# The end of a decoder layer with 16 experts: how the parts of a token lie in memory, how they are fetched, and who adds them

## The chip, the cores and the metric

One NeuronCore of a Trainium2 chip. The time is device microseconds of one execution; given are the median of three runs and, for the profile, the span of one profiled execution on that core. Engines are named as in the profile: PE is TensorE (matmul), PEld its weight load, DVE VectorE, ACT ScalarE, POOL GpSimd, SP SyncE (which only issues transfers here). A "q" behind a name is that engine's own instruction queue.

## What is computed

A decoder layer on x of 32 sequences x 128 tokens x 128 values, in three residual steps, each followed by a layer norm: a state-space mixer, a cross-attention to 77 context rows, and a mixture of 16 experts of which each token takes four. Only the third step matters here (shortened from the reference):

```python
def ffn(x, keys, w1, b1, w2, b2, rw, rb):
    logits = -sum((x[:, :, None] - keys) ** 2) + x @ rw.T + rb
    topv, topi = jax.lax.top_k(logits, 4)
    w = jax.nn.softmax(topv, axis=-1)
    hidden = gelu(einsum('bld,efd->blef', x, w1) + b1)
    exp_out = einsum('blef,edf->bled', hidden, w2) + b2
    sel = take_along_axis(exp_out, topi[..., None], axis=2)
    return sum(w[..., None] * sel, axis=2)
x = _layernorm(x + ffn(x, ...))
```

## The kernel before

Each engine has a program of its own, written out by hand; semaphores are the only order between engines. There are three stages.

**Groups (0 to about 330 us).** Eight groups (`GROUPS`) of four sequences (`GT`), 512 tokens, run through mixer, attention and routing in a software pipeline. A group's normalised x2 [128 partitions, 4, 128] is stored by ScalarE to `x2_dram` (`row_high`, line 741). For each of a token's four experts GpSimd scatters a row (the token split in two float16 halves, its weight, and a number: where the result has to go) to `rows_dram`, sorted by expert (line 580). That number comes from the table `dst_of` (made at line 500, counted up at line 1056): place k x 4096 + token, so that `parts_dram` holds four planes of all tokens, and a token's four parts lie 2 MB apart.

**Experts (about 360 to 624 us).** 80 steps of 256 rows. SyncE gathers a step's rows (`load_rows`, line 440, eight buffers, each reused when the scatter of eight steps before has landed), TensorE multiplies, ScalarE and VectorE do the activation and its split, VectorE scales by the weight into one of four buffers `y_s`, and GpSimd scatters 2 x 128 rows of 512 B to `parts_dram` (`send_parts`, line 599; semaphores `parts_sent0` to `3`).

**End (624 us to the end).** Again eight groups f of 512 tokens, with two buffers p = f % 2 of everything. SyncE loads x2 (line 451) and four planes of parts (line 456, 256 KB each, 512 B in a row); `x2_back` lies behind the experts' buffers in the arena, so the first two groups' x2 can be loaded while the experts run; the parts' two buffers are refilled when the sum of two groups before is done (`sum`). GpSimd adds parts 2 and 3 (`pair_sum`, line 610). VectorE (`sum_parts`) adds x2 and part 0 (line 1211), part 1 (1214) and the pair sum (1217) into `total[p]`, then the moments of the four sequences (`moments_of`, lines 1222 and 1226). GpSimd makes 1 / sqrt(var + eps) (`inv_sqrt`: lines 549 and 551, an addition and a power). VectorE makes `neg_mean` (line 1234) of group f - 1 after the additions of group f. ScalarE normalises with four ACTIVATE (line 802, `norm_out`), signals `normed`, and stores the group (line 806). The first addition of group f waits until group f - 2 is normalised, since `total` has two buffers. TensorE does nothing in this stage. The loops over f are hardware loops (`Fori`), on SyncE, GpSimd, ScalarE and VectorE.

`conv_hi` and `conv_lo` hold the mixer's weights, [128, 4, 512] words each; TensorE uses them in the groups' stage only.

## Time and profile before

| | |
|---|---|
| median of three runs | 682.69 us (681.09 to 683.46) |
| the profiled execution, its own time | 683.18 us |
| its span | 681.3 us, 17490 instructions |
| busy over the span | PE 79%, DVE 68%, POOL 60%, ACT 52% |
| moved | 62.83 MB, of it 72498 of 82581 packets under 2 KB |
| costliest groups of instructions outside TensorE | scatters of parts (L599) 159.5 us, scatters of rows (L580) 131.0 us, both GpSimd |

The shares are means over three stages with different limits. The change is in the last stage, some 57 us long; what it is worth is read from that stage: which wait ends last there. Busy GpSimd or VectorE elsewhere says nothing on it.

### The profile page before, as it was taken

To read this page: it belongs to the slowest core of one execution; us is meant where nothing else is said; L and a number is where in the kernel's file an instruction comes from. 1 tells how busy PE (TensorE), PEld (TensorE's weight loads), DVE (VectorE), ACT (ScalarE), POOL (GpSimd) and SP (SyncE) were. 2 spreads that over 40 slices of the span, in tenths; PEclk is the share of its full clock that TensorE was granted. 3 is DMA by queue.
4 is the path that set the end of the run, shared out by engine and by line. 5 is a ranking of instruction groups with operands and counts; after the bars stand their busy time and mean duration, and the time that the engine had idled before them with its cause. 6 is when DMAs were issued, how large, how long until landed. Compare 5 with 4: busy or idle time off the path is not lost.

```text
span 681.3 us, 17490 instructions
## 1 busy us (share of the span) xinstructions
PE 537.7 (79%) x5099; PEld 472.2 (69%) x5100; DVE 466.2 (68%) x1217; ACT 356.8 (52%) x802; POOL 407.1 (60%) x438
## 2 busy tenths in 40 slices
PE   3999999899999999953208999999999999992000
PEld 3878888777777787742107889889899899892000
DVE  1855687687878787873815787787787787782675
ACT  0445565465656565632206667667667667670133
POOL 5233245768686868667762665665565566664564
PEclk9999999899999999975557999999999999997555
DMA  7021122323232322222583322232232223222894
GB/s 259 16 56 57 48 72 75 96 81 100 77 105 73 105 68 82 64 74 78 114 123 75 83 79 65 79 87 71 72 89 72 80 74 85 81 63 65 232 279 136
DMA packets 82581, 62.83 MB, mean 92 GB/s; under 512 B 14506, under 2 KB 72498, under 8 KB 82417
## 3 DMA queue, kind: packets, MB, share of 16 engines
q1 hardware_dynamic: 62498, 39.68, 21.7%
q0 software_dynamic: 9280, 17.08, 8.1%
q10 hardware_dynamic: 10768, 5.66, 3.4%
q8 instruction: 17, 0.28, 0.2%
q14 instruction: 18, 0.15, 0.1%
HBM read 38.99 MB, written 25.46 MB: 95 GB/s over the span
## 4 chain that ended last, share of the span: by engine, by line
PE 53%; DVE 13%; POOL 13%; issue 12%; DMA 5%; ACT 2%; SPq 1%; POOLq 0%; ACTq 0%; DVEq 0%
POOL rows_dram L580 9%; PE bank L1257 8%; PE bank L1258 8%; PE bank L1259 8%; PE bank L1504 6%; PE bank L1503 6%; PE bank L1505 5%; DMA arena<-parts_dram 3%; PE bank L1477 3%; POOL rstd L551 2%; PE bank L1265 2%; PE bank L1507 1%; PE bank L1349 1%; DMA arena<-in_xT_dram 1%; DVE x L966 1%
## 5 line engine op out<-in xcount | busy, mean ns | idle before, releaser
L599 POOL DMA_INDIRECT parts_dram<-arena x160 | 159.5, 997 | 109.6 <-issue 60.5
L776 ACT ACTIVATE arena<-bank,b_s 128x256 f32<-128x256 f32 x320 | 132.5, 465 | 73.1 <-DVE arena L1171 61.6
L580 POOL DMA_INDIRECT rows_dram<-rows,pos x128 | 131.0, 1023 | 60.4 <-issue 35.3
L1503 PE MATMUL bank<-w,arena 128*128 x640 | 122.9, 220 | 1.8 <-DVE arena L1171 1.8
L1504 PE MATMUL bank<-w,arena 128*128 x640 | 122.2, 220 | 0.0
L1505 PE MATMUL bank<-w,arena 128*128 x640 | 121.7, 219 | 0.0
L1257 PE MATMUL bank<-arena,w_hi 128*128 128x256 f16 x320 | 88.3, 276 | 0.4
L1259 PE MATMUL bank<-arena,w_hi 128*128 128x256 f16 x320 | 88.1, 275 | 0.0
L1258 PE MATMUL bank<-arena,w_lo 128*128 128x256 f16 x320 | 88.1, 275 | 0.0
L1180 DVE TENSOR_TENSOR arena<-bank,arena 128x256 f32<-128x256 f32 x80 | 33.9, 424 | 59.6 <-PE bank L1505 59.6
L1503 PEld LDWEIGHTS bank<-w,arena 128*128 128x128 f16 x640 | 62.5, 98 | 6.9 <-issue 4.4
L1504 PEld LDWEIGHTS bank<-w,arena 128*128 128x128 f16 x640 | 62.4, 98 | 3.0 <-issue 0.2
L1505 PEld LDWEIGHTS bank<-w,arena 128*128 128x128 f16 x640 | 62.7, 98 | 0.0
L1477 PE MATMUL bank<-ident,arena 128*128 128x128 f16 x320 | 31.7, 223 | 32.1 <-DMA arena<-rows_dram 27.6
L1163 DVE TENSOR_TENSOR arena<-arena 128x512 f16<-128x512 f32 x80 | 54.9, 686 | 0.8 <-ACT arena L782 0.8
L1257 PE MATMUL bank<-x_lo,conv_hi 128*128 128x512 f32 x128 | 54.6, 427 | 1.0 <-ACT arena L660 1.0
L1171 DVE TENSOR_TENSOR arena<-arena 128x512 f16<-128x512 f32 x80 | 54.4, 680 | 0.0
L1258 PE MATMUL bank<-x_hi,conv_lo 128*128 128x512 f32 x128 | 52.2, 408 | 0.0
L1259 PE MATMUL bank<-x_hi,conv_hi 128*128 128x512 f32 x128 | 51.9, 406 | 0.0
L782 ACT ACTIVATE arena<-arena 128x512 f16<-128x512 f32 x80 | 50.4, 630 | 2.8
L1157 DVE COPY arena<-bank 128x512 f16<-128x512 f16 x80 | 33.4, 417 | 20.1 <-PE bank L1477 20.0
L657 ACT ACTIVATE arena<-bank,convb_half 128x512 f32<-128x512 f32 x32 | 22.0, 688 | 47.8 <-PE bank L1259 45.2
(223 smaller groups left out, 1322.9 us busy)
## 6 DMA issues: line engine op xcount, KB each, us to landing
arena<-rows_dram SPq DMA_DIRECT2D x80, 130.0 KB, 2.3
arena<-parts_dram SPq DMA_DIRECT2D x32, 256.0 KB, 5.0
w_stage<-in_w1T_dram SPq DMA_DIRECT2D x16, 256.0 KB, 3.8
w_stage<-in_w2T_dram SPq DMA_DIRECT2D x16, 256.0 KB, 3.0
parts_dram<-arena POOLq DMA_INDIRECT x160
arena<-in_xT_dram SPq DMA_DIRECT2D x4, 512.0 KB, 6.9
xT_g<-in_xT_dram SPq DMA_DIRECT2D x8, 256.0 KB, 3.8
arena<-in_x_dram SPq DMA_DIRECT2D x8, 256.0 KB, 3.0
```

What stands on the lines that cost most here:

```text
L580: pool.indirect_dma_start(rows_dram, bass.IndirectOffsetOnAxis(ap=pos[p][:, n:n + 1], axis=0), rows[p][:, t, k, :], None).then_inc(sem(f"r ...
L599: pool.indirect_dma_start(parts_dram, bass.IndirectOffsetOnAxis(ap=dst, axis=0), y_s[b % Y_RING][:, i, :], None, bounds_check=limit, oob_i ...
L776: act.activation(hid[p][:, f, :], hb[:, (f % 2) * STEP:(f % 2 + 1) * STEP], ACT.Gelu, bias=b1_s[:, bass.ds(ex, 1), f:f + 1].rearrange("p e ...
L1163: v.tensor_tensor(h[:, 0:2, 1, :], wide[:, 0:2, :], h[:, 0:2, 0, :], ALU.subtract).then_inc(sem("hid_low"), 1)
L1171: v.tensor_tensor(h[:, 2:4, 1, :], wide[:, 2:4, :], h[:, 2:4, 0, :], ALU.subtract).then_inc(sem("hid_low"), 1)
L1257: mm(ps, lhi, rlo, start=start, stop=False)
L1258: mm(ps, llo, rhi, start=False, stop=False)
L1259: return mm(ps, lhi, rhi, start=False, stop=stop)
L1477: ins = nc.tensor.transpose(turn_ps[p][:, hl, i * P:(i + 1) * P], xg[b][:, i, hl * D // 2:(hl + 1) * D // 2].bitcast(F16), ident16[:, :])
L1503: mm(ps, h[:, f, 1, rows_of_i], w2[:, 0, :], start=(f == 0), stop=False)
L1504: mm(ps, h[:, f, 0, rows_of_i], w2[:, 1, :], start=False, stop=False)
L1505: ins = mm(ps, h[:, f, 0, rows_of_i], w2[:, 0, :], start=False, stop=(f == NF - 1))
```

## The change

Five things, all in the handing back of the experts' results.

- `dst_of` counts place = 16 x (partition of the group) + 4 x (sequence) + k within a group of 2048 places: a group's parts are one block of 1 MB in which each partition's sixteen rows of 512 B, 8 KB, lie side by side.
- One load of 1 MB per group takes the place of four of 256 KB; there are four buffers (`PART_BUFS`) instead of two, each with its own semaphore, so the first four loads wait for nothing but the scatters, and load f waits for the sum of group f - 4.
- x2 is stored with 2 KB per partition in a row, and read back into `conv_hi` and `conv_lo` in two loads of 1 MB (four groups each), issued behind the last gather of rows.
- The sum of parts 2 and 3 is made by TensorE: two products with the float32 identity into one of two banks, start on the first and stop on the second. VectorE's third addition reads the bank. GpSimd keeps the two instructions of the root.
- The hardware loops of the end are written out.

```diff
-        x2_dram = nc.dram_tensor("x2_dram", [SEQS, L, D], F32).ap()
+        x2_dram = nc.dram_tensor("x2_dram", [GROUPS, P, GT * D], F32).ap()
...
-        parts = [take(TOPK, GT * D) for _ in range(2)]
+        parts = [take(GT, TOPK, D) for _ in range(PART_BUFS)]
...
-        used["at"] = expert_words
-        x2_back = [take(GT, D) for _ in range(2)]
+        x2_back = [w[:, :, :].bitcast(F32).rearrange("p j (h c) -> p (j h) c", c=GT * D) for w in (conv_hi, conv_lo)]
...
+            sp.wait_ge(sem("counts"), 1)
             for p in range(2):
                 sp.wait_ge(sem(f"x2_stored{p}"), 16 * (GROUPS // 2))
-                load_x2(p, p)
+            for n in range(2):
+                sp.dma_start(x2_back[n], x2_dram[n * GROUPS // 2:(n + 1) * GROUPS // 2, :, :].rearrange("g p n -> p g n")
+                             ).then_inc(sem("x2_loaded"), 16)
             for q in range(Y_RING):
                 sp.wait_ge(sem(f"parts_sent{q}"), 16 * HALVES * (STEPS // Y_RING))
-            for p in range(2):
-                load_parts(p, p)
-            with sp.Fori(1, GROUPS // 2) as i:
-                for p in range(2):
-
-                    sp.wait_ge(sem("sum"), 3 * (2 * i + p - 1))
-                    load_x2(2 * i + p, p)
-                    load_parts(2 * i + p, p)
+            for f in range(GROUPS):
+                if f >= PART_BUFS:
+                    sp.wait_ge(sem("sum"), 3 * (f - PART_BUFS + 1))
+                sp.dma_start(parts[f % PART_BUFS].rearrange("p t k d -> p (t k d)"), parts_v[f, :, :]
+                             ).then_inc(sem(f"parts_loaded{f % PART_BUFS}"), 16)
...
-            pool.iota(dst_of[0][:, :], [[L, GT], [TOKENS, TOPK]], base=0, channel_multiplier=1,
+            pool.iota(dst_of[0][:, :], [[1, GT * TOPK]], base=0, channel_multiplier=GT * TOPK,
...
-            pair_sum(0, 0)
-            with pool.Fori(0, GROUPS // 2 - 1) as i:
-                for p in range(2):
-                    pair_sum(2 * i + p + 1, 1 - p)
-                    root(2 * i + p, p)
-            pair_sum(GROUPS - 1, 1)
-            for f in (GROUPS - 2, GROUPS - 1):
-                root(f, f % 2)
+            for f in range(GROUPS):
+                inv_sqrt(f % 2, mv[f % 2][:, :, 1], "mv2", f + 1, "rstd2", f + 1)
...
-                act.dma_start(x2_dram[bass.ds(GT * c, GT), :, :].rearrange("s l d -> l s d"), x2[p][:, :, :]
-                              ).then_inc(sem(f"x2_stored{p}"), 16)
+                act.dma_start(x2_dram[bass.ds(c, 1), :, :].rearrange("o p n -> (o p) n"),
+                              x2[p][:, :, :].rearrange("p t d -> p (t d)")).then_inc(sem(f"x2_stored{p}"), 16)
...
-                v.tensor_tensor(tot, x2_back[p].rearrange("p t d -> p (t d)"), parts[p][:, 0, :], ALU.add
-                                ).then_inc(sem("sum"), 1)
+                x2_f = x2_back[f // (GROUPS // 2)][:, f % (GROUPS // 2), :].rearrange("p (t d) -> p t d", t=GT)
+                v.tensor_tensor(tot, x2_f, part[:, :, 0, :], ALU.add).then_inc(sem("sum"), 1)
...
-                v.tensor_tensor(tot, tot, parts[p][:, 3, :], ALU.add).then_inc(sem("sum"), 1)
+                v.tensor_tensor(tot, tot, banks[f % 2][:, :].rearrange("p (t d) -> p t d", t=GT), ALU.add
+                                ).then_inc(sem("sum"), 1)
...
+            for f in range(GROUPS):
+                pe.wait_ge(sem(f"parts_loaded{f % PART_BUFS}"), 16 * (f // PART_BUFS + 1))
+                if f == 0:
+                    pe.wait_ge(sem("xgT"), STEPS)
+                if f >= 2:
+                    pe.wait_ge(sem("sum"), 3 * (f - 1))
+                for k in (2, 3):
+                    ins = mm(banks[f % 2][:, :].rearrange("p (t d) -> p t d", t=GT), ident[:, :],
+                             parts[f % PART_BUFS][:, :, k, :], start=(k == 2), stop=(k == 3))
+                ins.then_inc(sem("pair_sum"), 1)
```

SyncE's program at the end, before: behind the loop over the gathers (L440) stand x2 (L451) and parts (L456) of two groups, then a loop over the other six.

```order
L440 DMA arena<-rows_dram 128x2x130
L444 REGISTER_ALU
L444 COMPARE_AND_BRANCH
L451 DMA arena<-x_dram 128x4x128 [waits x2_stored0]
L451 DMA arena<-x_dram 128x4x128 [waits x2_stored1]
L456 DMA arena<-parts_dram 128x4x128 [waits parts_sent2,parts_sent3,parts_sent1,parts_sent0]
L456 DMA arena<-parts_dram 128x4x128 x7
L466 UNCONDITIONAL_BRANCH
L466 ISA
L451 ISA [waits sum]
L451 DMA arena<-x_dram 128x4x128
```

The same place after (L454 is x2, L461 parts):

```order
L440 DMA arena<-rows_dram 128x2x130
L444 REGISTER_ALU
L444 COMPARE_AND_BRANCH
L454 DMA conv_hi<-x_dram 128x4x512 [waits x2_stored1,x2_stored0,counts]
L454 DMA conv_lo<-x_dram 128x4x512
L461 DMA arena<-parts_dram 128x2048 [waits parts_sent2,parts_sent3,parts_sent1,parts_sent0]
L461 DMA arena<-parts_dram 128x2048 x3
L461 DMA arena<-parts_dram 128x2048 [waits sum] x4
L76 UNCONDITIONAL_BRANCH [waits stored1,stored0]
```

All of x2 now stands ahead of the wait for the scatters, four loads of parts instead of eight stand behind it without a further wait, and the rest is four loads in place of thirty transfers in a loop.

GpSimd's program at the end, before: from the end of the loop over the scatters, with the pair sum (L610) and the root (L549, L551).

```order
L603 COMPARE_AND_BRANCH
L610 TENSOR_TENSOR arena<-arena 128x512 [waits parts_loaded0]
L617 UNCONDITIONAL_BRANCH
L617 ISA
L610 TENSOR_TENSOR arena<-arena 128x512 [waits parts_loaded1]
L92 REGISTER_ALU
L549 TENSOR_TENSOR var_e<-mv,eps 128x4 [waits mv2]
L551 TENSOR_TENSOR rstd<-var_e,minus_half 128x4 [waits rstd2_e]
```

TensorE's program at the end, after: the last products of the experts (L1477 to L1479), then the pair sums (L1516), of which the first three groups are shown; before, its program ends with the experts.

```order
L1477 MATMUL bank<-w_16,arena 128x128 [waits hid_low]
L1478 MATMUL bank<-w_16,arena 128x128
L1479 MATMUL bank<-w_16,arena 128x128
L1516 MATMUL bank<-arena,ident 128x512 [waits xgT,parts_loaded0]
L1516 MATMUL bank<-arena,ident 128x512
L1516 MATMUL bank<-arena,ident 128x512 [waits parts_loaded1]
L1516 MATMUL bank<-arena,ident 128x512
L1516 MATMUL bank<-arena,ident 128x512 [waits sum,parts_loaded2]
```

The pair sum has moved from GpSimd, where it stood ahead of each root, to TensorE, where from group 2 on it waits for the sum of two groups before.

## Rows read from the trace of the kernel before

**Rows 1.** The page, share of the DMA engines in 40 slices (tenths).

```profile
DMA  7021122323232322222583322232232223222894
```

**Rows 2.** Stretches of the end: length, busy us by engine, granted clock, DMA share, GB/s.

```profile
630.00:632.00 2.00, 0.00 (x0) 0.00 (x0) 0.00 (x0) 0.00 (x0) 0.00 (x0) 0.50 1.00 291
...
652.00:658.00 6.00, 0.00 (x0) 0.00 (x0) 4.42 (x13) 1.68 (x5) 3.33 (x3) 0.50 1.04 304
```

**Rows 3.** The chain that ended last, 560 to 632: start us, us, what.

```profile
626.31 6.10 DMA arena<-parts_dram
```

**Rows 4.** SyncE's queue by time: start us, us, what it issued.

```profile
601.54 0.93 SPq L451 DMA_DIRECT2D arena<-x_dram  x2
624.59 6.96 SPq L456 DMA_DIRECT2D arena<-parts_dram  x8
```

**Rows 5.** Instructions of the end by time: start, us, engine, line, [idle before, releaser].

```profile
632.43 0.69 DVE L1211 TENSOR_TENSOR arena<-arena 128x512 f32<-128x512 f32 x1 [12.24 <-DMA arena<-parts_dram]
...
636.94 0.69 DVE L1211 TENSOR_TENSOR arena<-arena 128x512 f32<-128x512 f32 x1
...
642.64 0.69 DVE L1211 TENSOR_TENSOR arena<-arena 128x512 f32<-128x512 f32 x1 [1.80 <-DMA arena<-parts_dram]
...
649.65 1.46 POOL L551 TENSOR_TENSOR rstd<-var_e,minus_half 128x4 f32<-128x4 f32 x1
650.34 0.69 DVE L1217 TENSOR_TENSOR arena<-arena 128x512 f32<-128x512 f32 x1
...
653.64 1.26 POOL L610 TENSOR_TENSOR arena<-arena 128x512 f32<-128x512 f32 x1 [2.53 <-DMA arena<-parts_dram]
653.69 1.76 DVE L1211 TENSOR_TENSOR arena<-arena 128x512 f32<-128x512 f32 x1 [1.01 <-DMA arena<-parts_dram]
...
668.50 0.16 DVE L1234 SCALAR_TENSOR_TENSOR neg_mean<-mv,rstd 128x4 f32<-128x4 f32 x1 [0.35 <-POOL rstd L551]
668.61 0.87 DVE L1222 BATCH_NORM_STATS2 stats<-arena 128x6 f32<-128x128 f32 x4
668.70 1.65 ACT L802 ACTIVATE arena<-arena,neg_mean,rstd 128x128 f32<-128x128 f32 x4 [3.51 <-DVE neg_mean L1234]
669.64 0.38 DVE L1226 BATCH_NORM_AGGREGATE mv<-stats 128x2 f32<-128x6 f32 x4 [0.15 <-DVE stats L1222]
...
670.46 1.42 DVE L1211 TENSOR_TENSOR arena<-arena 128x512 f32<-128x512 f32 x1 [0.45 <-ACT arena L802]
...
676.55 0.16 DVE L1234 SCALAR_TENSOR_TENSOR neg_mean<-mv,rstd 128x4 f32<-128x4 f32 x1 [1.46 <-POOL rstd L551]
```

**Rows 6.** Transfers: a stretch of the start; issues with KB each and us to landing.

```profile
8.00:10.00 2.00, 0.00 (x0) 0.00 (x0) 0.00 (x0) 0.00 (x0) 1.68 (x5) 1.00 1.07 442
...
arena<-in_xT_dram SPq DMA_DIRECT2D x1, 512.0 KB, 5.6
...
w_stage<-in_w2T_dram SPq DMA_DIRECT2D x16, 256.0 KB, 3.0
```

**Rows 7.** Float32 operations: min/median/max ns of a row; by time; mean ns by shape.

```profile
L1399 PE MATMUL bank<-x1T_s,wq_s x16: 592/667/1050, 71.4 to 306.8; 128*128 128x512 f32 x16
...
242.96 1.10 PE L1399 MATMUL bank<-x1T_s,wq_s 128*128 128x512 f32 x2
...
L1259 PE MATMUL bank<-x_hi,conv_hi 128*128 128x512 f32 x128 | 51.9, 406 | 0.0
...
L947 DVE TENSOR_TENSOR arena<-bank,arena 128x512 f32<-128x512 f32 x16 | 10.9, 682 | 1.1 <-PE bank L1349 1.1
```

**Rows 8.** Late experts: a stretch; two steps' first sends; the last scatter's landing.

```profile
604.00:605.00 1.00, 1.00 (x22) 1.00 (x20) 0.58 (x2) 0.97 (x3) 0.69 (x2) 1.00 0.92 270
...
603.34 0.98 POOL L599 DMA_INDIRECT parts_dram<-arena  x1 [0.71 <-issue]
...
606.33 0.98 POOL L599 DMA_INDIRECT parts_dram<-arena  x1 [0.72 <-issue]
...
622.38 2.12 DMA parts_dram<-arena
```

More of the change, by code:

```diff
@@ L56 @@
 ROWS_RING, Y_RING, HID_RING = 8, 4, 4
+PART_BUFS = 4
 STEPS += -STEPS % ROWS_RING
@@ L605, in _ @@
                     send_parts(ROWS_RING * i + b, b)
-            def pair_sum(f, p):
-                pool.wait_ge(sem(f"parts_loaded{p}"), 8 * (TOPK + 1) * (f - p + 2))
-                pool.tensor_tensor(parts[p][:, 3, :], parts[p][:, 2, :], parts[p][:, 3, :], ALU.add
-                                   ).then_inc(sem("pair_sum"), 1)
-            def root(f, p):
-                inv_sqrt(p, mv[p][:, :, 1], "mv2", f + 1, "rstd2", f + 1)
-            pair_sum(0, 0)
-            with pool.Fori(0, GROUPS // 2 - 1) as i:
-                for p in range(2):
-                    pair_sum(2 * i + p + 1, 1 - p)
-                    root(2 * i + p, p)
-            pair_sum(GROUPS - 1, 1)
-            for f in (GROUPS - 2, GROUPS - 1):
-                root(f, f % 2)
+            for f in range(GROUPS):
+                inv_sqrt(f % 2, mv[f % 2][:, :, 1], "mv2", f + 1, "rstd2", f + 1)
         @block.scalar
@@ L807, in norm_out @@
                               ).then_inc(sem(f"stored{p}"), 16)
-            for f in range(2):
-                norm_out(f, f)
-            with act.Fori(1, GROUPS // 2) as i:
-                for p in range(2):
-                    norm_out(2 * i + p, p)
+            for f in range(GROUPS):
+                norm_out(f, f % 2)
         @block.vector
@@ L1055, in chosen @@
                                 ).then_inc(sem("row_dst"), 1)
-                v.tensor_scalar(dst_of[1 - p][:, :], dst_of[p][:, :], float(GTOK), None, ALU.add
+                v.tensor_scalar(dst_of[1 - p][:, :], dst_of[p][:, :], float(GTOK * TOPK), None, ALU.add
                                 ).then_inc(sem("dst_next"), 1)
@@ L1206, in sum_parts @@
             def sum_parts(f, p):
[L1207 to L1209 removed]
+                part, tot = parts[f % PART_BUFS], total[p]
+                dve.wait_ge(sem(f"parts_loaded{f % PART_BUFS}"), 16 * (f // PART_BUFS + 1))
+                if f >= 2:
                     dve.wait_ge(sem("normed"), f - 1)
[L1211 to L1212 removed]
+                if f == 0:
+                    dve.wait_ge(sem("x2_loaded"), 32)
+                x2_f = x2_back[f // (GROUPS // 2)][:, f % (GROUPS // 2), :].rearrange("p (t d) -> p t d", t=GT)
+                v.tensor_tensor(tot, x2_f, part[:, :, 0, :], ALU.add).then_inc(sem("sum"), 1)
                 dve.wait_ge(sem("sum"), 3 * f + 1)
[L1214 removed]
+                v.tensor_tensor(tot, tot, part[:, :, 1, :], ALU.add).then_inc(sem("sum"), 1)
                 dve.wait_ge(sem("pair_sum"), f + 1)
                 dve.wait_ge(sem("sum"), 3 * f + 2)
[L1217 removed]
+                v.tensor_tensor(tot, tot, banks[f % 2][:, :].rearrange("p (t d) -> p t d", t=GT), ALU.add
+                                ).then_inc(sem("sum"), 1)
             def moments_of(f, p):
@@ L1241, in summed @@
                 moments_of(f, p)
-            for f in range(4):
+            for f in range(GROUPS):
                 summed(f, f % 2)
-            with dve.Fori(2, GROUPS // 2) as i:
-                for p in range(2):
-                    summed(2 * i + p, p)
             neg_means(GROUPS - 1, (GROUPS - 1) % 2)
@@ L1532, in _ @@
                 down(j, j % ROWS_RING, ex[j - STEPS])
+            for f in range(GROUPS):
+                pe.wait_ge(sem(f"parts_loaded{f % PART_BUFS}"), 16 * (f // PART_BUFS + 1))
+                if f == 0:
+                    pe.wait_ge(sem("xgT"), STEPS)
+                if f >= 2:
+                    pe.wait_ge(sem("sum"), 3 * (f - 1))
[3 more added lines that the diff above has]
+                ins.then_inc(sem("pair_sum"), 1)
 _INS = ["x", "xT", "ctxT", "in_wT", "conv_w", "conv_b", "norm_w", "out_wT", "dt_bias", "a_log", "d_param",
```

13 lines of the change are left out of this document (1 added, 12 removed).

## Prediction

> **What bounds the kernel now.** I read the page's forty slices first, to find the stretch that the change touches. In the last slices the DMA engines are at 8 and 9 tenths [rows 1]. That is the end of the program: after the experts, eight groups of 512 tokens each fetch four weighted expert outputs per token ("parts") and x2, add them up and normalise. Next I read the table by stretches for the end [rows 2]: from 630 to 632 us the DMA engines are wholly busy at 291 GB/s while no compute engine works, and from 652 to 658 they are still at a share of 1.04 and 304 GB/s while VectorE is busy for 4.42 of 6 us. The chain of waits names what ended last: its longest piece in the end is a transfer of parts of 6.10 us [rows 3]. SyncE's queue shows why: x2 of two groups was fetched at 601.54, under the experts, but parts can only start at 624.59, when the last scatter has landed, and SyncE needs 6.96 us merely to issue the first eight loads [rows 4].
>
> So the end lasts from 624.59 to 681.3, 56.7 us. Three numbers describe it [rows 5]. VectorE's first addition begins at 632.43, 7.8 us after the first load was issued. The first addition of group 2 begins at 642.64 and that of group 7 at 670.46, so a group takes 27.82 / 5 = 5.56 us. From the start of group 7 to the end are 10.84 us.
>
> **The change part by part.** I rebuild these numbers in terms of the profiled execution (683.18 us with a span of 681.3).
>
> *Start of the first load.* The last scatter's landing frees it, and nothing before that moves: 624.59 stays.
>
> *Parts side by side.* One load of 1 MB replaces four of 256 KB, and a partition reads 8 KB in one row instead of sixteen of 512 B. Nearest rows: at the program's start, rows of 4 and 8 KB move at 442 GB/s [rows 6], against 291 and 304 with 512 B. For the first megabyte's landing I have three estimates. A load of 256 KB in rows of 2 KB takes 3.0 us; with 0.79 MB more at 442 GB/s, 1.8, that is 4.8 after the issue, at 629.4. The program's first 512 KB took 5.6 from a standing start and beside another load; with 1.2 for the second half, 6.8, at 631.4. The upper end is today's 632.43. I take 630.0, nearer to the first, since the queues are empty and nothing moves beside it: 2.4 us earlier. The three loads behind it should follow about 2.4 us apart (1.05 MB / 442 GB/s), and VectorE needs a group every 4 us, so they wait in memory; the fifth load is issued when group 0 is summed and has two groups' time.
>
> That longer rows are faster at all is what the trace says. The Trainium skill, "DMA: Bandwidth & Descriptors", Specifications, puts line rate at transfers of 512 B and more, by which these loads would gain nothing. The two rates above speak against it here.
>
> *Pair sums on TensorE.* GpSimd loses eight additions (one of 1.26 us is in [rows 5]), TensorE gains sixteen products with the identity, two to a group. With float32 operands and 512 columns, one such product stands in the trace as two rows, 1.10 us in all at the high clock; one row is 0.67, so the second starts 0.43 after the first and the rest, 0.24, is run-out [rows 7]. TensorE does nothing in the end and its granted clock is 0.50, 1.2 GHz [rows 2], so I price it there: four rows 0.86 apart, 3.45, and twice the run-out, 0.5: 3.95 us for a group. VectorE has its first two additions done after 1.45 us, so for group 0 the third waits about 2.6 us. Later groups are hidden: TensorE may run a group ahead (two banks) and needs less than 4 us where VectorE takes over 4. At the high clock a pair costs about 2.0 us, which would help group 0 alone. The operand has four runs of 128 with a stride; the convolutions read such runs at 0.41 us a row, no slower than the plain ones. The third addition now reads a bank: 0.68 us, as now [rows 7].
>
> *VectorE without GpSimd's addition beside it.* One of VectorE's additions took 1.76 us next to GpSimd's, instead of 0.69 [rows 5]; in six of eight groups one was stretched so, by 0.7 to 1.1 us. That goes. What is late next is a ring [rows 5]: `neg_mean` at 668.50, ScalarE's normalisation from 668.70 for 1.65, the first addition's wait for `normed` until 670.46, so 1.96 us; then three additions of 0.69 with their gaps, 2.2, and 0.05 back to `neg_mean`: 4.2 us for a group. Its bounds: 3.9, VectorE's own work (2.2 + 0.16 + 1.41 and gaps) if the wait vanished, and 4.5, the 5.23 us between the first additions of groups 6 and 7 less their 0.7 of stretch. GpSimd's root (0.65 + 1.46 at most) is done before the third addition is.
>
> *x2 read back early, no loop.* At about 602, 2 MB move where 0.5 MB did; in 604 to 605 such loads took 0.92 of the DMA engines while TensorE was busy throughout [rows 8]. Behind them on SyncE stand only the parts, and all gathers of rows are issued before. I take 0; the bound is one scatter's landing twice as long, +2.1 us, and nothing below, since no one waits for x2 alone today. SyncE's refilling for six groups, some 0.4 us for x2 and 2 for parts, leaves the chain; it is part of the 5.56. Storing x2 in rows of 2 KB is awaited two groups later: 0.
>
> *Sum*, from 630.0: third addition of group 0 at 634.05, done 634.75; its moments (1.41) to 636.2; additions of group 1 to 638.45; `neg_mean` 0 at 638.5; first addition of group 2 at 640.46; five groups of 4.2 to 661.5; additions to 663.7; `neg_mean` 6 and moments to 665.3; root and wait 1.46 to `neg_mean` 7 at 666.8; from there as now, 681.3 - 676.55 = 4.75 [rows 5], to 671.5. Against 681.3: -2.4 for the start, +0.25 for the first two groups, -6.8 for the cadence, -0.8 after the start of group 7: **-9.7 us**, 673.5 for the profiled execution. That one lay 0.49 above the median of 682.69, so the forecast is **673.0**.
>
> **The rivals.**
>
> *The loads stay as slow as now.* They then land first at 632.4 and every 3.6 us (1.05 MB / 291 GB/s), still under the ring's 4.2: +2.4, 675.4. For it: the engines' share is full today. Against: 442 GB/s in long rows. Chance 0.13.
>
> *GpSimd blocks VectorE again, with its roots.* If the first addition had to wait for the end of the power instruction, it would start 1.8 us after the moments instead of 0.45: +1.35 for six groups, 681.1, no change that can be measured. The row against it: an addition at 650.34 took 0.69 inside a power instruction of 1.46 (649.65) [rows 5]. Chance 0.03. The Trainium skill, "SBUF — State Buffer", Who interferes with whom, has it that a VectorE instruction with two inputs there and a GpSimd instruction that reads there block each other for the whole instruction. By that rule this rival would be the forecast; the trace agrees for GpSimd's addition and not for its power.
>
> *The scatter gets slower (other side).* Consecutive rows of a scatter, neighbouring tokens, went to places 512 B apart; now a token's place is 2 KB and partitions lie 8 KB apart. A step takes 2.99 us and its two sends 2.3; with four output buffers a landing may take 4 x 2.99 - 2.3 = 9.7 us before VectorE waits, and the last took 2.1 [rows 8]. Below that only the very end pays. Gain and loss balance where each of 80 steps grows by 9.7 / 80 = 0.12, at a landing of 10.2. At 11 us a step is 3.3, +26, 699. No row speaks for it. Chance 0.05.
>
> *TensorE becomes the bound.* If strided float32 rows took twice the 1.2 GHz price, a pair is 7.9 us: 630 + 8 x 7.9 + 0.7 + 7.6 = 701.5, median 703; it loses from 5.4 us a pair on. The convolutions' rows speak against it. Chance 0.03.
>
> *Elsewhere* (instruction fetch in the unrolled end, x2 holding up the last scatters): 2 to 4 us more, 676. Chance 0.06.
>
> **How the numbers follow.** My case has 0.70. Within it the start runs from 629.4 to 632.4 and the cadence from 3.9 to 4.5 (-1.5 to +1.5), so 670.5 to 676. With the first and the last rival the range of 669.5 to 677.5 holds some 0.8, the runs' own scatter of a microsecond included. A measurement of this kernel cannot tell less than about 0.3% from no change, that is 680.6 to 684.7. Faster: 0.70 + 0.13 + 0.06 and a little for weak forms of the other rivals, 0.90. Same 0.04. Slower 0.06.
>
> **What would show it.** The trace after should have: one load a group, the first landing near 630; some 400 GB/s in the first 10 us of them; VectorE's additions at 0.69 throughout; first additions 4.2 us apart, each released by ScalarE and not by a DMA; a wait of about 2.6 us for TensorE in group 0 alone; GpSimd with roots only. If first additions wait for parts, the rate is wrong; if third ones wait for TensorE in every group, the pair's price; if the experts' steps grow beyond 2.99 us, the scatter.

## The result, and the profile after

The changed kernel takes **671.72 us** (median of four executions, 669.18 to 675.96) against 683.02 for the kernel before beside it: a ratio of 0.9855, 95% interval 0.9813 to 0.9897. The forecast was 673.0 with a range of 669.5 to 677.5. The profiled execution took 674.03 us with a span of 672.1. Its single times lie further apart than those of the kernel before (681.09 to 683.46); the experiments come back to that.

The page's slices, to be held against [rows 1]: the end is shorter, its first half still fills the DMA engines, and the packets fell from 82581 to 60598.

```profile
DMA  7012122323232313122392322232222323331872
...
DMA packets 60598, 62.84 MB, mean 93 GB/s; under 512 B 14026, under 2 KB 47442, under 8 KB 59409
```

Two stretches of the end (length; ScalarE's busy us; TensorE's granted clock; DMA share; GB/s). The first eight us of the loads run at 425 GB/s, where [rows 2] had 291 and 304; from 636 us on it is 317, of which 279 are loads and the rest stores (3.91 of 4.43 MB).

```profile
core 0: us, ACT busy (x), PEclk, DMA share, GB/s
626.00:634.00 8.00, 0.00 (x0) 0.50 1.01 425
636.00:650.00 14.00, 4.88 (x12) 0.88 0.92 317
```

SyncE's queue, which answers to [rows 4], and the first product of the experts: x2 at 600.21, all of it; the first load of parts at 623.23.

```profile
357.70 1.23 PE L1451 MATMUL bank<-ident,arena 128*128 128x128 f16 x8 [27.88 <-DMA arena<-rows_dram]
...
600.21 0.38 SPq L454 DMA_DIRECT2D conv_hi<-x_dram  x1
...
623.23 21.77 SPq L461 DMA_DIRECT2D arena<-parts_dram  x8
```

VectorE by time, as in [rows 5] (start, us, engine, line, [idle before, releaser]). L1188 is the first addition of a group, L1193 the third, which reads TensorE's bank, L1211 `neg_mean`.

```profile
628.15 0.69 DVE L1188 TENSOR_TENSOR arena<-conv_hi,arena 128x512 f32<-128x512 f32 x1 [9.26 <-DMA arena<-parts_dram]
...
631.99 0.69 DVE L1193 TENSOR_TENSOR arena<-arena,bank 128x512 f32<-128x512 f32 x1 [2.42 <-PE bank L1516]
...
634.03 0.66 DVE L1188 TENSOR_TENSOR arena<-conv_hi,arena 128x512 f32<-128x512 f32 x1
...
638.37 0.69 DVE L1188 TENSOR_TENSOR arena<-conv_hi,arena 128x512 f32<-128x512 f32 x1 [0.48 <-ACT arena L779]
...
642.44 0.69 DVE L1188 TENSOR_TENSOR arena<-conv_hi,arena 128x512 f32<-128x512 f32 x1 [0.42 <-ACT arena L779]
...
650.16 0.69 DVE L1188 TENSOR_TENSOR arena<-conv_lo,arena 128x512 f32<-128x512 f32 x1 [4.07 <-ACT arena L779]
...
654.24 0.69 DVE L1188 TENSOR_TENSOR arena<-conv_lo,arena 128x512 f32<-128x512 f32 x1 [0.43 <-ACT arena L779]
...
662.39 0.69 DVE L1188 TENSOR_TENSOR arena<-conv_lo,arena 128x512 f32<-128x512 f32 x1 [0.17 <-ACT arena L779]
...
667.50 0.16 DVE L1211 SCALAR_TENSOR_TENSOR neg_mean<-mv,rstd 128x4 f32<-128x4 f32 x1 [1.46 <-issue]
```

From group 2 on, groups follow each other every 4.07 us (638.37 to 642.44, 650.16 to 654.24, and so on) instead of every 5.56. One step is 7.72 us instead: 642.44 to 650.16. VectorE waited for ScalarE there, and ScalarE's rows say for what:

```profile
640.69 1.65 ACT L779 ACTIVATE arena<-arena,neg_mean,rstd 128x128 f32<-128x128 f32 x4 [2.42 <-DVE neg_mean L1211]
...
648.41 1.65 ACT L779 ACTIVATE arena<-arena,neg_mean,rstd 128x128 f32<-128x128 f32 x4 [6.08 <-DMA out_dram<-arena]
```

The normalisation of group 2 writes into the buffer from which group 0's output is being stored (`y_out` has two). That store was issued at 638.29 and landed 10.0 us later, by the line of the stores:

```profile
DMA to landing us min/median/max: 2.3/2.3/10.0
```

So the transfer that VectorE no longer waits for on its way in came back, once, on the way out: 7.72 - 4.07 = **3.65 us** of a new wait. The list of waits from 622 us on (engine, line, waited for: us in total, times, longest) has it beside those that were forecast:

```profile
ACT arena L779 <- DMA out_dram<-arena: 6.1, 1, 6.1
DVE arena L1188 <- ACT arena L779: 6.0, 6, 4.1
DVE arena L1193 <- PE bank L1516: 2.4, 1, 2.4
```

Where the time went, of the spans: 681.3 - 672.1 = 9.2. The start of the first load is 1.36 earlier, its landing after the issue 2.92 shorter (7.84 to 4.92), the first two groups are unchanged (10.21 and 10.22), the next five 3.80 shorter (27.82 to 24.02, the new wait included), the rest after group 7's start 1.13 (10.84 to 9.71).

### The profile page after: what moved, and what is told of

Read it like the earlier page. It is cut to its first block and busy times, and to the rows that moved or that the text cites. A ratio compares the mean times of both kernels' runs of the same rounds, so it can differ in the third digit from the quotient of the medians.

```text
span 672.1 us, 17394 instructions
## 1 busy us (share of the span) xinstructions
PE 560.5 (83%) x5131; PEld 480.0 (71%) x5132; DVE 458.6 (68%) x1217; ACT 357.0 (53%) x802; POOL 390.0 (58%) x430
## 5 line engine op out<-in xcount | busy, mean ns | idle before, releaser
L1477 PE MATMUL bank<-w,arena 128*128 x640 | 123.0, 220 | 1.8 <-DVE arena L1145 1.8
L1479 PE MATMUL bank<-w,arena 128*128 x640 | 121.8, 219 | 0.0
L1477 PEld LDWEIGHTS bank<-w,arena 128*128 128x128 f16 x640 | 62.5, 98 | 7.0 <-issue 4.4
L1479 PEld LDWEIGHTS bank<-w,arena 128*128 128x128 f16 x640 | 62.7, 98 | 0.0
```

The lines of the kernel that those rows point to most:

```text
L1477: mm(ps, h[:, f, 1, rows_of_i], w2[:, 0, :], start=(f == 0), stop=False)
L1479: ins = mm(ps, h[:, f, 0, rows_of_i], w2[:, 0, :], start=False, stop=(f == NF - 1))
```

## The experiments

Nine more kernels, and the changed one, rows2k and planes each a second time. Medians stand beside the kernel before of the same series; nostore and the second runs of rows2k and planes (rows2k_2, planes_2) were executed once and have no median. The last two columns (us) are from the profiled executions: from the issue of the first load behind the last scatter to the end of the span (56.7 in the kernel before), and the slowest store; a second number is from the second run. The first of the two columns leaves out when the experts happened to end, which the profiles show to differ by 4 us.

| | us | before | ratio, 95% | first load to end | longest landing of a store |
|---|---|---|---|---|---|
| after, first series | 671.72 | 683.02 | 0.9855 (0.9813 to 0.9897) | 48.9 | 10.0 |
| again | 672.29 | 683.23 | 0.9853 (0.9828 to 0.9878) | 48.6 | 9.8 |
| y4 | 670.47 | 683.24 | 0.9819 (0.9799 to 0.9839) | 45.3 | 6.0 |
| rows2k | 671.13 | 683.24 | 0.9832 (0.9807 to 0.9857) | 46.5, 46.0 | 7.0, 6.9 |
| planes | 670.88 | 683.24 | 0.9824 (0.9804 to 0.9844) | 46.9, 46.9 | 5.8, 5.6 |
| poolsum | 673.73 | 683.24 | 0.9867 (0.9847 to 0.9886) | 49.2 | 4.4 |
| loadlate | 671.95 | 683.23 | 0.9829 (0.9811 to 0.9846) | 50.8 | 11.7 |
| twobufs | 676.18 | 683.23 | 0.9899 (0.9883 to 0.9915) | 50.3 | 6.1 |
| x2late | 678.80 | 684.02 | 0.9933 (0.9910 to 0.9955) | 55.9 | 11.1 |
| best | 667.81 | 683.23 | 0.9780 (0.9763 to 0.9797) | 40.9 | 8.9 |

Two questions were open: which part of the change brings the 11 us, and why a store takes 10. For the second I held three theories: A, the loads' packets of 8 KB stand ahead of the stores' rows of 512 B; B, the number of bytes in flight beside a store decides; C, it is the chance of an execution. The runs below show times of landing, not what a DMA engine does between two packets.

### y4: four output buffers

```diff
-        y_out = [take(GT, D) for _ in range(2)]
+        y_out = [take(GT, D) for _ in range(4)]
...
-                if not isinstance(f, int) or f >= 2:
-                    act.wait_ge(sem(f"stored{p}"), 8 * (f - p))
+                if f >= 4:
+                    act.wait_ge(sem(STORED[f % 4][0]), STORED[f % 4][1] + 16 * (f // 4))
```

> Four output buffers for the normalised groups instead of two (all else as in the changed kernel). In the changed kernel's profile the normalisation of group 2 waited 6.08 us for the store of group 0, and VectorE's first addition of group 4 thereby 4.07 us, 3.65 us more than a turn of the ring. Theory A (a store's packets take turns with the loads' long packets) and theory B (the store queues behind the loads' bytes) both say: the store of group 0 still lands some 10 us after its issue, but nobody waits for it, so first additions are 4.07 us apart throughout and the time falls by about 3.6 us, to some 668 against 671.7. Theory C (the wait is a chance of the one profiled run, and the runs' spread comes from elsewhere): no change.

No normalisation waited for a store and the first additions stand 4.07 us apart from group 2 on (638.59 to 658.96); the median is 670.47, not the 668 of A and B. ScalarE's row for group 2 shows the usual wait:

```profile
644.98 1.65 ACT L780 ACTIVATE arena<-arena,neg_mean,rstd 128x128 f32<-128x128 f32 x4 [2.43 <-DVE neg_mean L1212]
```

But the stores here landed in 6.0 us at most, not in the 10 of A and B, so this profile would not have waited with two buffers either (two allow some 6.5: from the issue at 638.29 in the changed kernel to a normalisation at 640.69 + 4.07). Against the changed kernel it gains 1.5 to 1.8 us by the differences to the kernel before, which the intervals do not separate. So y4 gives the stage without the wait, 45.3 us; that more buffers remove a wait that is there it does not show, nor why it is there.

### rows2k: a partition's 8 KB as four rows of 2 KB

```diff
-            pool.iota(dst_of[0][:, :], [[1, GT * TOPK]], base=0, channel_multiplier=GT * TOPK,
+            pool.iota(dst_of[0][:, :], [[L * TOPK, GT], [1, TOPK]], base=0, channel_multiplier=TOPK,
...
-            parts_v = parts_dram.rearrange("(g p n) d -> g p (n d)", p=P, n=GT * TOPK)
+            parts_v = parts_dram.rearrange("(g t p k) d -> g p t (k d)", t=GT, p=P, k=TOPK)
```

> Parts laid so that a partition's 8 KB come as four rows of 2 KB, one per sequence (all else as in the changed kernel, two output buffers). Theory A: an engine alternates between the queues packet by packet, a store's 32 packets of 512 B per engine each stand behind one load packet; with 2 KB instead of 8 KB the store of group 0 lands in about 4 to 5 us instead of 10, ScalarE's wait of 6.1 us goes, and the time falls by about 3.6 us to 668. Theory B: bytes decide, the store still takes about 10 us and the time stays at 672. Both: the loads still run near 400 GB/s and the first lands within 5.5 us of its issue.

The first landing came 5.6 us after the issue (4.9 with 8 KB). The first four stores landed in 5.9, 6.4, 7.0 and 3.6 us, and two normalisations waited for them, 0.06 and 0.55 us beyond the usual 2.43. That is between the 4 to 5 us of A and the 10 of B, and the median, 671.13, cannot be told from the changed kernel's. A second run:

> The kernel with rows of 2 KB once more, for a second profile of its stores (5.9, 6.4 and 7.0 us in the first). If the length of a row sets how far behind a store may fall: 6 to 7 us again, a normalisation waits under 1 us. If it is the chance of the execution: up to 10 us, and first additions once 7 us apart.

Again 6.9 at most (single time 670.06), and again two waits, 0.19 and 0.30 us beyond 2.43:

```profile
648.35 1.65 ACT L779 ACTIVATE arena<-arena,neg_mean,rstd 128x128 f32<-128x128 f32 x4 [2.62 <-DMA out_dram<-arena]
...
652.73 1.65 ACT L779 ACTIVATE arena<-arena,neg_mean,rstd 128x128 f32<-128x128 f32 x4 [2.73 <-DMA out_dram<-arena]
```

### planes: the old layout with the new buffers

Rows of 512 B, four loads of 256 KB to a group, as before the change; four buffers, early x2 and TensorE's pair sum stay.

```diff
-            pool.iota(dst_of[0][:, :], [[1, GT * TOPK]], base=0, channel_multiplier=GT * TOPK,
+            pool.iota(dst_of[0][:, :], [[L, GT], [TOKENS, TOPK]], base=0, channel_multiplier=1,
...
-                sp.dma_start(parts[f % PART_BUFS].rearrange("p t k d -> p (t k d)"), parts_v[f, :, :]
-                             ).then_inc(sem(f"parts_loaded{f % PART_BUFS}"), 16)
+                for k in (2, 3, 0, 1):
+                    sp.dma_start(parts[f % PART_BUFS][:, :, k, :], parts_v[:, k, GT * f:GT * (f + 1), :]
+                                 ).then_inc(sem(f"parts_loaded{f % PART_BUFS}"), 16)
```

> Only the layout undone: four planes as before, rows of 512 B, four loads of 256 KB per group, but four buffers, x2 early and TensorE's pair sums kept. My prediction's reason (long rows load faster): loads at about 300 GB/s, the first megabyte lands some 7.8 us after its issue instead of 4.9 (+2.9), but stores land in about 5 us, so that ScalarE's wait (3.65) goes; first additions 4.1 us apart as the loads still come every 3.6 us; the two cancel and the time is 671 to 672. Rival: loads and stores together bind the groups at 4.5 us and more each, first additions wait for parts, 675 or more.

Issue at 623.91, first addition at 630.39: 6.5 us, so the new layout is worth 1.6 us there, not the 2.9 expected. How much of it is the longer rows was not separated from the issuing: the fourth load of the group is issued 1.7 us after the first, where the changed kernel needs one. After that nothing differs: 4.07 us a group, although loads and stores together move at only 290 to 341 GB/s from 632 us on, with the engines at a share of 1.15 and more.

```profile
623.91 28.07 SPq L462 DMA_DIRECT2D arena<-parts_dram  x32
...
630.39 0.69 DVE L1189 TENSOR_TENSOR arena<-conv_hi,arena 128x512 f32<-128x512 f32 x1 [10.82 <-DMA arena<-parts_dram]
...
640.62 0.69 DVE L1189 TENSOR_TENSOR arena<-conv_hi,arena 128x512 f32<-128x512 f32 x1 [0.48 <-ACT arena L780]
```

The median is 670.88, not above the changed kernel: with two output buffers, what the new layout brings at the start is lost in the stores. With four, y4, the profiled stage is the 1.6 us shorter (45.3 against 46.9), but the medians, 670.47 and 670.88, do not separate the two. A second run, for its stores:

> The kernel with parts in four planes (rows of 512 B) and four buffers once more, for a second profile of its stores. If only packets of 8 KB let one store fall far behind: again all stores land within 6 us and no normalisation waits for one. If it is the chance of the execution: one may land after 8 us or more, and a normalisation waits.

5.6 us at most, no normalisation waited: with 512 B a store fell behind in neither. Its single time is 675.22 because the first load was issued at 626.42; from there it takes 46.9 us, as in the first run.

### poolsum: the pair sum back on GpSimd

```diff
+            def pair_sum(f):
+                part = parts[f % PART_BUFS]
+                pool.wait_ge(sem(f"parts_loaded{f % PART_BUFS}"), 16 * (f // PART_BUFS + 1))
+                pool.tensor_tensor(part[:, :, 3, :], part[:, :, 2, :], part[:, :, 3, :], ALU.add
+                                   ).then_inc(sem("pair_sum"), 1)
...
-                v.tensor_tensor(tot, tot, banks[f % 2][:, :].rearrange("p (t d) -> p t d", t=GT), ALU.add
-                                ).then_inc(sem("sum"), 1)
+                v.tensor_tensor(tot, tot, part[:, :, 3, :], ALU.add).then_inc(sem("sum"), 1)
```

> Only the pair sum handed back to GpSimd (layout, buffers, early x2, no loops kept; TensorE idle in the end). My prediction's reason: VectorE's additions are stretched again next to GpSimd's in most groups by 0.7 to 1.1 us, so first additions are about 4.9 us apart instead of 4.07 (+4 to 5 over the groups), while group 0 no longer waits 2.4 us for TensorE (-1.5 to -2): 674 to 675. Rival (the layout did it all, and GpSimd's additions now lie beside ScalarE's part of the ring): first additions stay at 4.1, and the time is 670 as group 0's wait goes.

The ring is 4.95 us (638.02 to 662.77 in five groups), 0.88 more, and one addition of each of those groups pays it. GpSimd's row and VectorE's beside it:

```profile
638.89 1.66 POOL L602 TENSOR_TENSOR arena<-arena 128x512 f32<-128x512 f32 x1
...
639.54 1.56 DVE L1202 TENSOR_TENSOR arena<-arena 128x512 f32<-128x512 f32 x1
```

Alone the same addition takes 0.69. Group 0 gains 1.4 us (4.51 to the next first addition instead of 5.88), since GpSimd has its sum sooner than TensorE at a granted clock of 0.50 (1.2 GHz); group 1 loses 1.0. So 5 x 0.88 + 1.0 - 1.4 = 4.0 us in the stage (49.2 - 45.3 = 3.9), 3.3 between the medians of this kernel and of y4, neither of which waits for a store. Against the changed kernel, which does wait, it is 1.4 to 1.8 by the differences to the kernel before.

### again: the changed kernel once more

No edit.

> The changed kernel itself, once more, for a second profile and for its spread. Theory A (the store of group 0 always lands some 10 us after its issue, since the loads are ahead of it; ScalarE's normalisation of group 2 waits for it): an idle time of about 6 us in front of the normalisation of group 2 again, the first additions of groups 2 and 3 again 7.7 us apart, span about 672. Theory C (the landing varies from execution to execution around the 6.4 us that two output buffers allow; 10.0 us was one draw): the first store lands 5 to 7 us after its issue, the wait is under 1 us, all first additions are 4.1 us apart, span 668 to 669; the single times lie on 669 to 676.

The wait is there, one group later: group 1's store took 9.8 us, the normalisation of group 3 waited 3.35 us beyond the usual 2.43.

```profile
652.37 1.65 ACT L779 ACTIVATE arena<-arena,neg_mean,rstd 128x128 f32<-128x128 f32 x4 [5.78 <-DMA out_dram<-arena]
...
654.13 0.69 DVE L1188 TENSOR_TENSOR arena<-conv_lo,arena 128x512 f32<-128x512 f32 x1 [3.78 <-ACT arena L779]
```

The size is as A said, the place is not: group 0's store, which A had at 10 us, landed in 6.4. C, with 5 to 7 us, did not foresee 9.8. The nine times of the two series run from 669.2 to 676.0. The wait and the 4 us by which the experts' end differs would give such a spread; in how many of the nine there was a wait is not known.

### loadlate: fewer loads beside the first stores

```diff
-                    sp.wait_ge(sem("sum"), 3 * (f - PART_BUFS + 1))
+                    sp.wait_ge(sem("sum"), 3 * (f - PART_BUFS + 2))
```

> The loads of groups 4 to 7 are issued one group later (three in flight or waiting in memory, the fourth buffer idle), so fewer bytes lie ahead of the first stores. If a store's landing is set by the loads in flight: the first stores land in 3 to 5 us instead of 6 to 10, ScalarE never waits for them, first additions 4.07 us apart, median 669.5 to 671. If landings are a matter of the execution alone: 6 to 10 us again. If the loads need all four buffers: first additions wait for parts from group 4 on, 4.5 us and more apart.

The first two stores, which had fewer loads beside them, landed in 3.6 and 4.7 us, as B said (6.4 to 10.0 in the two profiles of the changed kernel). But the third took 11.7, with one load in flight at its issue and one issued behind it (two and two for the store of 10.0 us in the changed kernel), and the wait is the longest of all: the number of bytes alone does not decide. No first addition waited for parts but the first. The median is 671.95, above B's 669.5 to 671.

```profile
658.74 1.65 ACT L779 ACTIVATE arena<-arena,neg_mean,rstd 128x128 f32<-128x128 f32 x4 [7.77 <-DMA out_dram<-arena]
```

The stretches of that wait (length; ScalarE's busy us; TensorE's granted clock; DMA share; GB/s) show how little still moved:

```profile
650.00:654.00 4.00, 0.97 (x3) 0.88 0.98 303
654.00:656.00 2.00, 0.00 (x0) 0.50 0.45 150
656.00:658.00 2.00, 0.00 (x0) 0.88 0.11 39
658.00:660.00 2.00, 1.26 (x4) 0.98 0.03 9
```

From 656 to 658 the sixteen engines are at a mean share of 0.11, that is 1.8 engines' worth of work, and ScalarE still waits until 658.7. Of the 66 packets in that stretch 59 are of the stores' queue (group 3's store is in flight too) and 7 of the loads', and the load issued at 649.24, behind the store, lands after 9.2 us, 0.2 before it. So the store and the load behind it end together, it seems on the last one or two engines. That the other engines were done by then is argued from the share and not shown: the packets on record do not name their engine.

### nostore: no stores beside the loads

The outputs of groups 0 to 4 are not stored; that part of the computation is left out.

```diff
-                act.dma_start(out[bass.ds(GT * f, GT), :, :].rearrange("s l d -> l s d"), y_out[p]
-                              ).then_inc(sem(f"stored{p}"), 16)
+                if f >= 5:
+                    act.dma_start(out[bass.ds(GT * f, GT), :, :].rearrange("s l d -> l s d"), y_out[p]
+                                  ).then_inc(sem(f"stored{p}"), 16)
```

> The outputs of groups 0 to 4 are not stored (that part of the computation is left out), so nothing moves beside the loads of parts. If the loads slow down because stores run beside them: the loads stay at 410 to 440 GB/s until the last one, a packet of 8 KB at 0.31 us throughout, first additions 4.07 us apart, span 667 to 669. If the loads slow down for a reason of their own (memory, the additions beside them): some 320 GB/s from 636 us on as in the changed kernel, without a wait for a store.

The rival holds, at 290 GB/s instead of 320: the loads slow down with no store beside them (279 without the stores' bytes in the changed kernel). The columns are VectorE's busy us and count, clock, share, GB/s:

```profile
628.00:636.00 8.00, 2.84 (x7) 0.62 1.00 416
638.00:652.00 14.00, 11.43 (x41) 0.76 0.83 290
```

In part this is demand: with a load issued as its buffer comes free, every 4.13 us, 254 GB/s is all that is asked for on average, and the engines are not full (0.83). But the loads are slower too: the later four were each issued more than 3 us before the one ahead had landed, and still landed 3.2 to 4.6 us behind it, where the first four landed 2.5 to 2.9 us apart. The span, 671.3, is not lower than with stores, because the first load was issued only at 625.80; from there to the end are 45.5 us, as in y4, where no store is waited for.

### twobufs: two buffers of parts

```diff
-PART_BUFS = 4
+PART_BUFS = 2
```

> Two buffers of parts instead of four, as before the change; all else as changed: a load can only be issued when the group two before is summed, 5.9 us before VectorE wants it. If the four buffers bring a large share of the gain in cadence (5.56 to 4.07 less the 0.88 that the missing GpSimd additions bring, so about 0.6 us a group): first additions wait for parts from group 2 on, cadence 4.6 to 5, median 674 to 677. If they bring next to nothing, since a load in long rows lands in 5 us: 4.1 to 4.2 us apart, median 670 to 672.

The five groups from 640.74 to 666.02 take 5.06 us each, and the median is 676.18: 5.7 us over y4, which like this kernel waited for no store, and some 4 over the changed kernel by the differences to the kernel before. The loads come too late, and not only for the first addition:

```profile
643.50 0.69 DVE L1193 TENSOR_TENSOR arena<-arena,bank 128x512 f32<-128x512 f32 x1 [1.34 <-PE bank L1516]
...
655.02 0.69 DVE L1188 TENSOR_TENSOR arena<-conv_lo,arena 128x512 f32<-128x512 f32 x1 [1.13 <-DMA arena<-parts_dram]
...
658.85 0.69 DVE L1193 TENSOR_TENSOR arena<-arena,bank 128x512 f32<-128x512 f32 x1 [2.42 <-PE bank L1516]
```

A late load hits TensorE too: its pair sum starts at the landing, so VectorE's third addition waits 2.42 us again, as in group 0.

### x2late: x2 behind the last scatter

```diff
-            for n in range(2):
-                sp.dma_start(x2_back[n], ...).then_inc(sem("x2_loaded"), 16)
             for q in range(Y_RING):
                 sp.wait_ge(sem(f"parts_sent{q}"), 16 * HALVES * (STEPS // Y_RING))
+            for n in range(2):
+                sp.dma_start(x2_back[n], ...).then_inc(sem("x2_loaded"), 16)
```

> The two x2 transfers (2 MB) are issued behind the wait for the last scatter, ahead of the parts, and no longer under the experts. If reading x2 back early is worth what the transfer takes: 2 MB at the 420 to 440 GB/s of the first loads are 4.8 to 5.0 us, so the first landing of parts comes some 9.5 to 10 us after the first issue instead of 4.9, all else as in the changed kernel, median 675.5 to 678. Rival: x2 under the experts holds up the last scatters by as much as it saves; then the experts' last step and the last landing come earlier here, and the median stays at 671 to 673.

From the first issue to the first addition it takes 10.9 us instead of 4.9; the median is 678.80, 5.7 us over the changed kernel by the differences to the kernel before (10.94 and 5.22). Both have the store's wait. The rival falls: without x2 under them the experts took 265.3 us, with it 265.5.

```profile
625.35 0.38 SPq L456 DMA_DIRECT2D conv_hi<-x_dram  x1
...
626.32 26.77 SPq L461 DMA_DIRECT2D arena<-parts_dram  x8
...
636.24 0.69 DVE L1188 TENSOR_TENSOR arena<-conv_hi,arena 128x512 f32<-128x512 f32 x1 [15.26 <-DMA arena<-parts_dram]
```

### best: what the findings point to

Three buffers each for `total` and `y_out`, group 0's pair added by VectorE, and `neg_mean` of the group before between a group's moments and their aggregation.

```diff
-        total = [take(GT, D) for _ in range(2)]
-        y_out = [take(GT, D) for _ in range(2)]
+        total = [take(GT, D) for _ in range(3)]
+        y_out = [take(GT, D) for _ in range(3)]
...
-                if f >= 2:
-                    dve.wait_ge(sem("normed"), f - 1)
+                if f >= 3:
+                    dve.wait_ge(sem("normed"), f - 2)
...
+                if f == 0:
+                    v.tensor_tensor(tot, tot, part[:, :, 2, :], ALU.add).then_inc(sem("hid_low"), 1)
+                    dve.wait_ge(sem("hid_low"), 2 * STEPS + 1)
+                else:
+                    dve.wait_ge(sem("pair_sum"), f)
+                rest = part[:, :, 3, :] if f == 0 else banks[f % 2][:, :].rearrange("p (t d) -> p t d", t=GT)
...
                     v.bn_stats(stats[p][:, t, :], total[f % 3][:, t, :]).then_inc(sem("stats2"), 1)
+                if f >= 1:
+                    neg_means(f - 1, 1 - p)
```

> Three buffers for the sums and three for the outputs, so that neither the normalisation nor the store of the group two before is waited for; neg_mean of the previous group between the moments and their aggregation instead of ahead of them; group 0's pair added by VectorE (two additions of 0.69) instead of waiting 2.4 us for TensorE. If the cadence of 4.07 us is the ring through ScalarE (0.42 us of it waiting, 0.2 for neg_mean): VectorE alone sets it, 3.55 to 3.75 us, group 0 is 1.7 us shorter, median 666 to 667.5. Rival: the loads become the bound (1 MB and a store of 0.25 MB a group at 320 GB/s are 4.1 us): first additions wait for parts from group 4 on, cadence 4.1, median 668.5 to 670.

667.81 us, below both kernels and 0.3 above the range expected. From group 2 to group 6 VectorE has no wait left, and a group takes 3.46 us:

```profile
636.40 0.69 DVE L1201 TENSOR_TENSOR arena<-arena,bank 128x512 f32<-128x512 f32 x1 [0.82 <-PE bank L1523]
...
638.44 0.66 DVE L1191 TENSOR_TENSOR arena<-conv_hi,arena 128x512 f32<-128x512 f32 x1
...
641.90 0.66 DVE L1191 TENSOR_TENSOR arena<-conv_hi,arena 128x512 f32<-128x512 f32 x1
...
652.28 0.66 DVE L1191 TENSOR_TENSOR arena<-conv_lo,arena 128x512 f32<-128x512 f32 x1
```

One store took 8.9 us, and ScalarE waited for it (2.08 us idle instead of 1.8), but nobody waited for ScalarE: here more buffers did take up a slow store. The three edits were not run apart.

**On the stores.** With rows of 8 KB, four part buffers and a group every 3.5 to 4.1 us, the longest landings in six profiles are 10.0, 9.8, 11.7, 11.1, 8.9 and 6.0 us; with 2 KB 7.0 and 6.9; with 512 B 5.8 and 5.6. So the longest landings go with the loads' rows of 8 KB (A), as far as two profiles of each shorter row can say, and the execution decides which store it is and whether (C). Long rows alone are not enough: at slower cadences, poolsum's and twobufs', 8 KB gave 4.4 and 6.1. Why a store falls behind was not settled. A's picture of one packet each in turn is not shown: near the end of loadlate's slow store 59 store packets went with 7 of the loads'.

## Why the prediction was right, step by step

The total was right, and its main mechanism: a ring through ScalarE in place of the loads. That it came out within 1.3 us is in part luck, as the first row and the fourth of the table show. The terms, from the start of the first load on, as forecast and in the profiled execution:

| | forecast | measured | difference |
|---|---|---|---|
| first load issued | 624.59 | 623.23 | -1.36 |
| from there to the first addition | 5.4 | 4.92 | -0.5 |
| two groups | 10.46 | 10.22 | -0.24 |
| five groups | 21.0 | 24.02 | +3.0 |
| from group 7's start to the end | 10.0 | 9.71 | -0.3 |

*A term that was missing.* The sum has no step for the landing of a store, and that is the +3.0: five times 4.07 are 20.4, and 3.65 the wait. The stores were in the code and the slack of their two buffers was counted nowhere, though that of the experts' four `y_s` was. In the kernel before, from the issue of a store to the normalisation that writes into its buffer again were 8.5 to 10.3 us (6.2 for the last), and no store took over 5.6, by the line of its stores:

```profile
DMA to landing us min/median/max: 2.3/5.1/5.6
```

At 4.07 us a group the slack is 6.5. That alone still does: planes, with stores of up to 5.8 us, waits for none. Here a store of 10.0 us came with the shorter cadence. In size it is the rival "elsewhere" (2 to 4 us), in a place that it did not name. In this execution the other four rows, -2.4 together, made up for most of it, and the largest of them, -1.36, is no effect of the change.

*The start stays.* Right, with a spread that I had not counted: the experts took 265.5 us in both (359.06 to 624.59 before, 357.70 to 623.23 after) and 265.3 to 265.6 in all fourteen profiles, but they begin between 356.8 and 360.8, so the first load behind the last scatter is issued between 622.3 and 626.4 us. The 1.36 was there before the experts began and is no gain of the change. With the experts unchanged the rival of a slower scatter falls, and x2 under the experts is free, as put; x2late prices what its being early saves at 5.7 us.

*Parts side by side.* The landing was right (4.9, near the lower estimate), its cause only in part: planes lands in 6.5 with rows of 512 B. Of the 2.9 us since the kernel before, 1.6 are the layout, longer rows and one issue in place of four together; the other 1.3 were not isolated. As to the Trainium skill's rule in "DMA: Bandwidth & Descriptors", Specifications (line rate from 512 B on), the rates speak against it (291 and 425 GB/s), while the time comes out as by the rule: planes' ratio is 0.9824, the changed kernel's 0.9853 and 0.9855, with the wait for a store in it.

*Pair sums on TensorE.* 3.82 us from the first product to the release (628.17 to 631.99) against 3.95, the wait 2.42 against 2.6, and in group 0 alone. Right, with its condition: twobufs pays it again wherever a load is late.

*VectorE without GpSimd beside it.* Right: 0.66 to 0.69 throughout, and 0.88 a group when undone (poolsum). The rival on GpSimd's root falls: here is one in the changed kernel, and the first addition at 638.37 took 0.69 inside it.

```profile
638.25 1.01 POOL L542 TENSOR_TENSOR rstd<-var_e,minus_half 128x4 f32<-128x4 f32 x1
```

By the rule of "SBUF — State Buffer", Who interferes with whom (the Trainium skill), the root and the addition should have blocked each other; the trace agrees with it for GpSimd's addition of 512 elements a partition in poolsum (VectorE's took 1.56 instead of 0.69), not for its power of four.

*The ring.* 4.07 against 4.2, released by ScalarE each time. Best shows the bound that I had put at 3.9 for VectorE alone: with `neg_mean` moved and no wait it is 3.46.

*The loads stay as slow.* Not while four are issued in one go: they landed at 628.12, 631.05, 633.55 and 636.02. From 636 us on the 317 GB/s with stores are near the 304 of before, but 1.31 MB of parts and output every 4.07 us ask for no more than 322, so that number alone does not show slow loads. It costs nothing: with four buffers a load has three groups' time and more, not two as the prediction has it (in y4 some 14 us from the end of group 0's sum at 632.9 to group 4's first addition at 646.73), and even planes keeps up. So the early x2 (5.7 us) and the buffers carry the gain, then the pair sum; the buffers are worth 5.7 and the pair sum 3.3 to 4.0 against y4, some 4 and 1.4 to 1.8 against the changed kernel with its wait for a store. The new layout is worth 1.6 at the start, and with two output buffers nothing that could be measured. These are prices of undoing one part alone and don't add up to 11.

## What to carry to other kernels

When a stage gets a faster cadence, count the slack of every buffer in it again, the outgoing ones too: two output buffers allowed a store 8.5 us and more at one group in 5.6 us, and 6.5 at one in 4.1, and in the same change the slowest store went from 5.6 to 10.0. Before changing a layout for longer rows, ask whether anyone waits for the transfer once it has enough buffers; here depth and an early start brought what the rate did not. And a kernel whose times spread more than its predecessor's may have a wait that differs from execution to execution: one profile is not enough to price it.

## What was not expected of the hardware

- Loads of 8 KB rows run at 416 to 426 GB/s only while those issued in one go last (the first eight us; in x2late, with 6 MB issued together, 418 until 642). Issued one by one they run at 290 with no store beside them and at 279 with stores (317 with the stores' bytes), and with two buffers at 295 from the third load on. Little more was asked for (254 to 258), but in nostore each also landed 3.2 to 4.6 us behind the one ahead of it, instead of 2.5 to 2.9. Why stays open.
- One store of 256 KB in rows of 512 B can take up to 11.7 us beside loads of 8 KB rows, with 1.8 engines' worth of work on all sixteen near the end of it; alone it takes 2.3.
- Up to the experts' first product nearly the same code differs by 4 us from execution to execution (356.8 to 360.8), more than most terms of this study; the experts themselves then take 265.3 to 265.6 us each time.
